# Twelve weight splits taken from GpSimd's program and written into VectorE's

**Profiler page.** The page is one execution under the profiler, slowest core; times in us unless marked ns, Lnnn a source line. Parts: engine busy times, 40 slices in busy tenths (PEclk is TensorE's granted clock), DMA queues, the critical chain, the costliest instruction groups (busy, mean ns, idle before and its releaser), DMA issues.

```text
span 516.6 us, 6524 instructions
## 1 busy us (share of the span) xinstructions
PE 494.1 (96%) x2178; PEld 406.8 (79%) x2178; DVE 374.4 (72%) x570; ACT 176.9 (34%) x269; POOL 31.1 (6%) x22
## 2 busy tenths in 40 slices
PE   3858999999999999999999999999999999999997
PEld 3536788888888888888888888888888888888885
DVE  5898798668667698677666778696766864666664
ACT  3452423424433323324344142343344221333330
POOL 4495000000000000000000000000000000000000
PEclk9998999999999999999999999999999999999999
DMA  8653111213233110231323210122132210121001
GB/s 306 264 183 124 62 42 61 63 62 123 67 117 95 69 41 0 69 114 61 122 71 111 92 50 0 61 87 96 61 122 87 96 42 0 62 67 56 1 1 41
DMA packets 9952, 41.93 MB, mean 81 GB/s; under 512 B 1744, under 2 KB 1744, under 8 KB 9936
## 3 DMA queue, kind: packets, MB, share of 16 engines
q1 hardware_dynamic: 8208, 37.53, 21.0%
q10 hardware_dynamic: 1728, 4.20, 2.3%
HBM read 39.62 MB, written 2.10 MB: 81 GB/s over the span
## 4 chain that ended last, share of the span: by engine, by line
PE 91%; DVE 6%; DMA 1%; issue 1%; SPq 0%; ACT 0%; DVEq 0%
PE lin_ps L183 9%; PE lin_ps L184 9%; PE lin_ps L185 9%; PE act_ps L183 9%; PE act_ps L184 9%; PE act_ps L185 9%; PE out_ps L183 8%; PE out_ps L184 8%; PE out_ps L185 8%; PE aux_ps L183 1%; PE aux_ps L184 1%; PE aux_ps L185 1%; DVE w_sum L432 1%; DMA w_raw<-w_dram 1%; DVE xf_l L388 1%; PE aux_ps L267 1%
## 5 line engine op out<-in xcount | busy, mean ns | idle before, releaser
L329 ACT ACTIVATE act_out<-act_ps 128x512 f32<-128x512 f32 x96 | 57.4, 598 | 254.4 <-PE act_ps L185 247.5
L369 DVE SCALAR_TENSOR_TENSOR hid_f<-act_out,cur_mix,lin_ps 128x512 f32<-128x512 f32 x64 | 47.9, 749 | 75.7 <-PE lin_ps L185 75.3
L382 DVE TENSOR_TENSOR hid_l<-hid_f,hid_h 128x512 fp32r<-128x512 f32 x112 | 79.1, 706 | 3.9
L304 DVE TENSOR_TENSOR ring_l<-raw,ring_h 128x768 fp32r<-128x768 f32 x76 | 72.4, 952 | 0.0
L298 ACT ACTIVATE ring_h<-raw 128x768 fp32r<-128x768 f32 x80 | 66.9, 839 | 0.0
L380 DVE CAST hid_h<-hid_f 128x512 fp32r<-128x512 f32 x112 | 50.6, 451 | 4.9
L183 PE MATMUL act_ps<-x_h,ring_h 128*128 128x512 f32 x128 | 49.8, 389 | 0.0
L184 PE MATMUL act_ps<-x_h,ring_l 128*128 128x512 f32 x128 | 49.8, 389 | 0.0
L185 PE MATMUL act_ps<-x_l,ring_h 128*128 128x512 f32 x128 | 49.8, 389 | 0.0
L183 PE MATMUL lin_ps<-x_h,ring_h 128*128 128x512 f32 x128 | 49.8, 389 | 0.0
L184 PE MATMUL lin_ps<-x_h,ring_l 128*128 128x512 f32 x128 | 49.8, 389 | 0.0
(11 more groups left out here) (197 smaller groups left out, 866.7 us busy)
## 6 DMA issues: line engine op xcount, KB each, us to landing
raw<-w_dram SPq DMA_DIRECT2D x44, 768.0 KB, 4.4
x_f<-x_dram ACTq DMA_DIRECT2D x4, 512.0 KB, 4.2
out_dram<-out_sb ACTq DMA_DIRECT2D x8, 256.0 KB, 2.1
w_raw<-w_dram SPq DMA_DIRECT2D x3, 512.0 KB, 6.3
const_sb<-consts_dram SPq DMA_DIRECT2D x2, 256.0 KB, 7.0
w_raw<-w_dram SPq DMA_DIRECT2D x2, 256.0 KB, 7.4
const_sb<-consts_dram SPq DMA_DIRECT2D x1, 258.0 KB, 7.3
bias_sb<-bias_dram SPq DMA_DIRECT2D x4, 5.0 KB, 3.4
```

The source lines that it names most:

```text
L304: eng.tensor_tensor(l, src, h.bitcast(F32), ALU.subtract).then_inc(weight_split, 1)
L329: nc.scalar.activation(act_out[:, par, :], act_ps[par][:, :], ACT.Gelu_apprx_tanh).then_inc(act_done, 1)
L369: ins = nc.vector.scalar_tensor_tensor(out=hid_f[:, par, :], in0=act_out[:, par, :], scalar=cur_mix[:, e:e + 1], in1=lin_ps[par][:, :], op ...
L382: nc.vector.tensor_tensor(hid_l[:, buf, :], hid_f[:, par, :], hid_h[:, buf, :].bitcast(F32), ALU.subtract).then_inc(hid_split, 1)
```

**Old kernel.**

- Time, median of 3 runs: 519.35 us (518.29 to 521.04)
- Span of the profiled execution: 516.6 us (no time of its own is listed for it)
- PE busy: 494.1 us, 96% of the span
- DVE busy: 374.4 us, 72%
- ACT busy: 176.9 us, 34%
- POOL busy: 31.1 us, 6%

**Computes.**

```python
# layer 0: eight masked weights mixed by the condition
x = x + einsum(x, einsum(cond_8, weight * mask)) + bias
# layer 1: a base weight and eight low-rank ones mixed by the condition
x = x + einsum(x, W_base) + b_base + 2 * einsum(einsum(x, As), Bs, cond_8)
# layer 2: one expert, argmax(cond_8), hidden width 512
x = x + (silu(x @ Wu + bu) * (x @ Wg + bg)) @ Wd + bd
# layer 3: the top two of eight experts and a shared one, hidden width 1024
x = x + sum_e w[e] * mlp_e(x) + mlp_shared(x),  mlp(x) = (gelu(x @ G) * (x @ U)) @ D
```

**Patch.** POOL's loop over the twelve splits is deleted. DVE gets the same twelve calls: number 0 ahead of the addition of layer 1, number 1 ahead of the first layer-2 unit, 2 and 3 behind unit 0, 4 behind unit 1, 5 and 6 behind unit 2, and 7 to 11 behind the low halves of x for layer 3. `weigh_experts` moves from ahead of unit 0 to behind split 4, which is behind unit 1. ACT's, PE's and SP's programs are as before. The new DVE program shifts the line numbers behind it.

```diff
@@ POOL
             low_b(pool, 0)
             add_base(pool)
             low_w1(pool, 0)
-            for no in range(U2 + U3):
-                split_low(pool, no, lead_places(no))
@@ DVE
             after_layer0(dve, 0)
             front_low(dve, 0, 1)
+            split_low(dve, 0, lead_places(0))
             after_layer1(dve, 0, out_ps)
             front_low(dve, 0, 2)
-            weigh_experts()
+            split_low(dve, 1, lead_places(1))
             dve.wait_ge(bias2_loaded, 16)
             for n in range(U2):
                 unit_hidden(dve, n, n % 2, n % HID, "layer2", n, False)
+                if n == 0:
+                    split_low(dve, 2, lead_places(2))
+                    split_low(dve, 3, lead_places(3))
+                elif n == 1:
+                    split_low(dve, 4, lead_places(4))
+                    weigh_experts()
+                elif n == 2:
+                    split_low(dve, 5, lead_places(5))
+                    split_low(dve, 6, lead_places(6))
             after_layer2(dve, 0, U2)
             front_low(dve, 0, 3)
+            for no in range(7, U2 + U3):
+                split_low(dve, no, lead_places(no))
             copy_x3(dve)
```

**Outcome.** The kernel now needs 1.5% less time.

The changed kernel took 510.94 us (median of 4 runs, 510.82 to 512.37) against 519.17 us before (518.29 to 521.04): a ratio of 0.9848, with a 95% interval of 0.9825 to 0.987. That is 8.2 us less, where 6.8 was forecast. The profiled executions differ by 516.6 - 509.1 = 7.5 us.

The account below looks back on a forecast made before the run. PE's own work bounds the kernel behind the lead, whose end DVE's chain, stretched by POOL, sets. A gain of 7.2 us there and 0.4 lost at the loop give -6.8: from 519.35 to 512.5 us, range 510.6 to 516.0.

Parts of the forecast that it names:

- The slower rival: In the lead, something other than POOL stretches DVE's operations and stays: 6.8 us slower, 526.2 us; chance 0.04.
- rival 1: Whole kernel as worked out, with the mixing weights' bounds and 1 us for the rest: 511.0 to 514.5 us; chance 0.75.
- The start of the chain: From split 0 to unit 0's `hid_f`: layer 1's addition 0.2 us later, line 205 2.1 us earlier, `hid_f` at 30.1.
- The mixing weights: Ten tiny DVE operations in the lead, 8.93 us before: 2.0 us without POOL, bounds 1.6 and 3.0.
- PE beside it: PE in layer 2 keeps up with DVE, waiting 1.7 us ahead of unit 2 and 1.4 ahead of the last down product.
- The bill at the loop: Splits 7 to 11 delay DVE by 4.35 us, of which PE's third shared unit loses 0.4 us.
- The rival by which this lateness is handed on: At the loop, 2.1 us of lateness reaches a later PE product, 1.4 to 4.35 us lost: 513.5 to 516.5; chance 0.10.
- The rival on the clock: PE's clock falls in its new lead pauses of 1.7 and 1.4 us: 513.1 to 514.6 us; chance 0.08.
- The rule that was weighed: For the lead's saturated DVE, its first half spoke against the change; the trace bore out its second, `hid_h` 1.10 against 0.43.

Follow-up runs that it names:

- run 1: Kernel before, with only the mixing weights moved behind layer-2 unit 1 and all twelve splits kept on POOL: 520.52 us, ratio 1.0035.
- run 2: Changed kernel, with the mixing weights back ahead of layer-2 unit 0, so that only the splits moved: 509.82 us, ratio 0.9822.
- run 3: Changed kernel, with POOL also making twelve 128x768 subtractions whose results are thrown away: 525.89 us, ratio 1.0142.
- run 8: Changed kernel, with only splits 7 to 11 given back to POOL, behind DVE's split 6: 515.11 us, ratio 0.9921.
- run 4: Changed kernel, with POOL also filling a 128x768 tile with a constant twelve times, writing SBUF and reading none: 510.97 us, ratio 0.9844.
- Run 5: Kernel before, with 34 short useless matmuls in PE's 4.3 us pause for `hid_f` of unit 0: 518.17 us, ratio 0.9969.
- run 7: Changed kernel, with the mixing weights and split 2 ahead of layer-2 unit 0 and split 7 behind unit 3: 508.20 us, ratio 0.9785.

**Why the prediction was right, and where its sizes were off.**

**The cause** was right: DVE's chain sets the end of the lead, and POOL's subtractions stretch it. Runs 1 and 2 show that it is the splits and not the place of the mixing weights, and runs 3 and 8 that POOL's subtractions do it; that it is their reads is what run 4 speaks for, within its limits. The kernel before holds a comparison of its own, which the means of the earlier trace rows hide. POOL pauses there from 42.9 to 46.8 us, and unit 2, which falls into the pause, has the free times; the `hid_l` of unit 3, beside POOL's next splits, has not:

```profile
44.62 0.43 DVE L380 CAST hid_h<-hid_f 128x512 fp32r<-128x512 f32 x1
45.08 0.69 DVE L382 TENSOR_TENSOR hid_l<-hid_f,hid_h 128x512 fp32r<-128x512 f32 x1
...
48.93 2.18 DVE L382 TENSOR_TENSOR hid_l<-hid_f,hid_h 128x512 fp32r<-128x512 f32 x1
```
```profile
46.77 3.80 POOL L304 TENSOR_TENSOR shared_l<-raw,shared_h 128x768 fp32r<-128x768 f32 x2 [3.85 <-ACT shared_h L298]
```

**The slower rival and run 3.** The rival put the time at 526.2 us if the stretch stays, and run 3, with POOL kept busy beside DVE's splits, gave 525.9. That they meet so closely is luck. The rival had 8.93 us for the mixing weights and 4.35 for five splits at their free price; run 3 shows 4.57 and 4.98 + 2.51 + 1.73 = 9.2.

**The range.** The measured 510.94 lies inside the stated range, 510.6 to 516.0, but just below rival 1's own 511.0 to 514.5. No term of the sum gives the 0.4 by which the lower end goes below rival 1's, so that part of the hit is luck. Two things put the time so low: the mixing weights, and a difference between the profiled execution and the median; both follow below.

**The start of the chain.** Line 205 was put at 27.5 and came at 27.36, `hid_f` of unit 0 at 30.1 and came at 29.91, and DVE's new wait for the table load was put at 2.3 and is 2.35 us. The execution is itself 0.1 us ahead by then. PE's waits for DVE in the lead were more than the two that the prediction counts: the earlier trace rows have a third, of 1.04 us at 29.65, and the sum uses it rightly.

**The mixing weights** were mis-sized: 2.0 us taken, 1.51 measured. Two operations that don't wait for each other share one distance (0.23 us for the pair), so the measured time is even below my lower bound of 1.6, eight steps at 0.20.

**PE beside it.** The pause ahead of unit 2 was 1.62 us (1.7 forecast), and the one ahead of the last down product 0.72 (1.4 forecast), as DVE's chain ended 0.65 us earlier than forecast. The last down product came at 43.30 instead of 43.95, of which 0.5 are the mixing weights, and so the gain up to there is 51.17 - 43.30 = 7.9 us where 7.2 was forecast.

**The bill at the loop.** Forecast 0.4, measured 0.3: five splits, then the copy and the loop's first `hid_f` without a wait, and a product of PE that begins at 52.88 where its predecessors would allow 52.48 + 0.23 = 52.71; the rest of the 0.3 lies in the matmuls behind that wait, the first of which is followed after 0.34 us instead of 0.23.

```profile
47.06 4.43 DVE L304 TENSOR_TENSOR shared_l<-raw,shared_h 128x768 fp32r<-128x768 f32 x5
...
52.15 0.68 DVE L366 TENSOR_TENSOR hid_f<-act_out,lin_ps 128x512 f32<-128x512 f32 x1
```

The rival by which this lateness is handed on didn't come: PE is full from there on.

**From the span to the median.** 7.9 - 0.3 gives the 7.5 of the spans (with rounding), 0.7 over the forecast. The medians differ by 8.2. The remaining 0.7 was outside the sum: the profiled execution of before was one of its faster ones. In the comparisons of the last four runs its spans were 516.2 to 519.3 us at a mean clock of 0.997 to 0.987, while three of the four executions of the changed kernel have spans of 509.0 to 509.2 and the fourth 510.6, at 0.997. The longer executions of the kernel before are those with the lower mean clock; where in them it was low is not on record. The change removes the pause behind which it fell in the profiled one. Run 5, in which only that pause is filled, has the same span and a median 1.3 us lower; that the change removes this same spread is my reading, not shown by itself.

**One argument was weak.** The rival on the clock was given little chance because a pause of 1.86 us had no low clock behind it. Run 5 has a pause of the same 1.86 us with one, and the profiled execution of run 7 a pause of 2.16 us. The forecast came out since the clock held in the changed kernel's pauses of 1.62 and 0.72 us in the profiled execution, but the row did not prove that it would. That is luck in part: one execution in four had a mean clock of 0.997 and took 512.37 us.

**The rule that was weighed** says in the Trainium skill (Perfetto Trace Analysis, Optimizing Scalar/DVE Operations) that a saturated VectorE may be helped by GpSimd, but that between these two it might not help. Run 8 agrees with the second half: five splits on GpSimd cost DVE 4.9 us and save it 4.35, and they cost the kernel 4.2 us, as DVE had a wait to do most of this work in.

**What to carry to other kernels.**

Before giving VectorE's work to GpSimd, compare the time of the same VectorE operation beside GpSimd and alone: where tiny operations take nearly as long as GpSimd's large ones (1.70 us for 128 x 4 here), the helper holds VectorE up. When work comes back, put it into the waits that the engine already has (a table load of another engine, the end of an accumulation): moved there, 3.2 us of work delayed nothing that was measured, and the time fell from 510.9 to 508.2 us.

**What the runs showed of the hardware.**

- While both engines go on issuing, both are slower: DVE's split goes from 0.95 to about 2.5 us, and POOL's twelve subtractions take 27.43 us, 2.29 each with their short waits for each other. Of the splits in the earlier trace rows, those beside the mixing weights' tiny operations take 1.80 to 1.84 us and those beside `xf_l` up to 2.28.
- DVE's operations with one PSUM input, `hid_f` and the addition to x, keep their 0.75 us beside POOL's subtractions; the reciprocal of 128 x 4 keeps its 0.17, but the multiplication by a constant on 128 x 8, also with one input, took 1.67 us beside them in the kernel before and 0.17 alone in the changed one.
- The same pause of PE, 1.86 us, came once without and once with a low clock behind it.
